# Later weights fetched from the latent attention's block, and broadcast reads of the routing in halves of four experts

## The chip, the core and the metric

The kernel runs on one core of a Trainium2 chip. The metric is the device time of one execution in microseconds. A core has five engines with an instruction queue each: TensorE (PE, matrix products; its weight loads are listed as PEld), VectorE (DVE), ScalarE (ACT), GpSimd (POOL) and SyncE (SP), which here only issues DMAs and waits. All data has to be brought from HBM into the on-chip memory by DMA.

## The reference, cut to what matters

Thirty-two sequences of 256 tokens with 128 features go through eight layers, each added back to x after a layer norm:

```python
x = x + latent_attention(layernorm(x))          # L0, 16 heads, softmax, low rank
x = x + moe_top2(layernorm(x))                  # L0, 8 experts
x = x + linear_attention_small(layernorm(x))
x = x + moe_top2(layernorm(x))                  # the same weights again
x = x + linear_attention_large(layernorm(x))    # L1
x = x + expert_choice_ffn(layernorm(x))
x = x + delta_rule_mixer(layernorm(x))
x = x + expert_choice_ffn(layernorm(x))
```

The change touches what stands between the first norm and the first layer, and the two `moe_top2` layers. Of those the routing matters here:

```python
scores = softmax(xt @ gate_w.T)                 # 8 experts
top_vals, idx = top_k(scores, 2)
for e in range(8):                              # xs = xt * weight of the expert
    h  = silu(xs @ w1[e].T + b1[e])
    x2 = h @ w2[e].T + b2[e]
    x3 = xs @ w3[e].T + b3[e]
    y += x2 * x3 * (idx == e)
y += silu(xt @ sw1.T) * (xt @ sw2.T) @ sw3.T    # shared part
```

Each token is multiplied by the weight of the expert, so every expert needs its weight for each token, laid along the free axis and the same on all 128 partitions.

## The kernel before, in words

x stays on chip for the whole program (64 tiles of 128 tokens). The program is a row of stages. A stage (class `Stage`) owns its buffers and semaphores; in it each engine has an instruction list of its own (`nc.Block()`), and within it the engines meet only through semaphores. At the stage's end GpSimd clears each semaphore of the stage, one instruction per semaphore, and then all five engines meet at a barrier (L80 in the profile). So a stage lasts as long as its slowest engine, SyncE included.

The stages in order are: `load` (x in four parts on SyncE, constants and the first layer's weights "A" on ScalarE), then for each of the eight layers a short stage `finish_stats` (mean and reciprocal deviation of all tiles from the collected statistics: seven VectorE operations, one root on ScalarE, a reciprocal) and the layer's own stages, and `store`.

`finish_stats` takes an argument `on_sync`, a list of instructions for SyncE in its block. For layer 0 this is `fetch_second` (L2704 to L2706): it issues one DMA for each weight of the groups B, C, E and G, that is of all later layers but the expert-choice ones (4 MB in 34 DMAs). For layer 1 it is `wait_second`, which waits until all of them have landed. `fetch_late` and `wait_late` do the same for group F around the large linear attention.

`latent_attention` (L204 on) is the first layer. Its block (L279) has lists for TensorE, ScalarE, GpSimd and VectorE, and none for SyncE. It first multiplies weights together (L284, copied by ScalarE at L459 to L469), then works through 32 sequences: two straight, the rest in a loop.

`top2_ffn` (L788 on) runs twice, as `ffn_b` and `ffn_d`. Three stages prepare: layer norm and gate, softmax, the top two (DVE L818 to L829). The main stage works on 16 groups of 512 tokens, n = 0 to 15. ScalarE copies the transposed routing to `gT` (L981), SyncE writes it to HBM as `route` (L872) and reads it back for each n with the same values to all 128 partitions, into `gB[n % 2]`, 128 x 8 x 512 values (L879). The reads for n = 0 and n = 1 are issued at once; that for a later n waits until the last expert of n-2 has been masked (`masked`), which frees the buffer.

VectorE takes `gB` in two operations per expert: `scale` (L995) makes the scaled tokens xs that TensorE multiplies, and `mask` (L1004). `scale` waits for `gB_in[s]` at expert 0 only. The order on VectorE is written out by hand: `front` does the scales of experts 0 and 1 and the shared part (L1000), then `one` does the scales of 2 and 3, and the scale of expert e+4 follows `second(n, e)` (L1010), the product with expert e's output. TensorE's first expert product of n = 0 (L903) stands behind the shared part's product L1000. n = 0's `front` stands ahead of the loop. A helper, `residual` (L153, L156), adds the result to x and collects the statistics of the next norm.

Of the kernel before, what the change touches and what calls it, by code (L numbers as in the profile page):

```python
# [19 lines left out]
P = 128  # L20
# [149 lines left out]
def finish_stats(sh, name, on_sync=None):  # L170

    nc = sh.nc
    with Stage(nc, name) as st:
        ch = st.chain()
        var_ready, std_ready = st.semaphore("var_ready", 1), st.semaphore("std_ready", 1)
        dm, var = st.sb("dm", [P, sh.tiles]), st.sb("var", [P, sh.tiles])
        with nc.Block() as block:
            s, mean, rstd = sh.stats, sh.mean[:, 0:sh.tiles], sh.rstd[:, 0:sh.tiles]

            if on_sync:  # L180
                block.sync(on_sync)

            @block.vector
            def _(vec):
                c = Chain(vec, ch)
                vec.tensor_tensor(mean, s[:, :, 1], s[:, :, 4], ALU.add)
                vec.tensor_tensor(var[:], s[:, :, 2], s[:, :, 5], ALU.add)
                c.link(vec.tensor_tensor(dm[:], s[:, :, 1], s[:, :, 4], ALU.subtract))
                c.link(vec.tensor_tensor(dm[:], dm[:], dm[:], ALU.mult))
                c.link(vec.tensor_scalar(dm[:], dm[:], 0.25, LN_EPS, ALU.mult, ALU.add))  # L190
                vec.scalar_tensor_tensor(var[:], var[:], 1.0 / D, dm[:], ALU.mult, ALU.add).then_inc(var_ready.sem, 1)
                c.link(vec.tensor_scalar(mean, mean, 0.5, None, ALU.mult))

                vec.wait_ge(std_ready.sem, 1)
                vec.reciprocal(rstd, var[:])

            @block.scalar
            def _(act):

                act.wait_ge(var_ready.sem, 1)  # L200
                act.activation(var[:], var[:], ACT.Sqrt).then_inc(std_ready.sem, 1)


def latent_attention(sh, w):  # L204
# [10 lines left out]
    with Stage(nc, "latent") as st:  # L215
# [61 lines left out]
            return not isinstance(n, int) or n >= 0  # L277

        with nc.Block() as block:  # L279

            @block.tensor
            def _(pe):
# [505 lines left out]
def top2_ffn(sh, w, name):  # L788
# [6 lines left out]
    nc, NE, NS, SH = sh.nc, 8, sh.seqs, 2  # L795
    NI, N2, STEPS = NS // 2, 2 * T, NE + 2
    half = sh.tiles // 2
    TL = min(16, half)
    NB, rows = sh.tiles // TL, NE * TL
    with ExitStack() as ctx:  # L800
# [4 lines left out]
        route = nc.dram_tensor(f"{name}_route", [NB, NE, TL * P], F32, kind="Internal").ap()  # L805
# [29 lines left out]
        with Stage(nc, name) as st:  # L835
            touch, gT = st.sb("touch", [P, 1]), st.sb("gT", [rows, NB, P])
            gB = [st.sb(f"gB{s}", [P, NE, N2]) for s in range(2)]
# [3 lines left out]
            X, H, Z = ([st.ps(f"{n}{j}_ps", 512) for j in range(2)] for n in "xhz")  # L841
            ch = st.chain()
            ready, gT_ps, gT_sb = (st.semaphore(n, 1) for n in ("ready", "gT_ps", "gT_sb"))
            stored, gB_in = st.semaphore("stored", 16), [st.semaphore(f"gB{s}_in", 16) for s in range(2)]
            scaled, masked = st.semaphore("scaled", NE, True), st.semaphore("masked", NE, True)
            x_ps, h_ps, act_done = (st.semaphore(n, STEPS, True) for n in ("x_ps", "h_ps", "act_done"))
            t1_done, down, d_taken = (st.semaphore(n, NE, True) for n in ("t1_done", "down", "d_taken"))
# [3 lines left out]
            def ago(eng, sig, n, m):  # L851

                eng.wait_ge(sig.sem, sig.now(n, m) if m > 0 else sig.last(n, m + sig.per))
# [10 lines left out]
            def tokens(n):  # L864
                return xT_all[:, bass.ds(n * N2, N2)]

            with nc.Block() as block:

                @block.sync
                def _(sync):  # L870
                    sync.wait_ge(gT_sb.sem, 1)
                    sync.dma_start(route.rearrange("n e (t s) -> (e t) n s", s=P), gT[:]).then_inc(stored.sem, 16)  # L872
                    sync.wait_ge(stored.sem, 16)
                    for n in range(NI):
                        if n >= 2:
                            sync.wait_ge(masked.sem, masked.now(n - 2))
                        t = 4 * n
                        src = route[t // TL, :, t % TL * P:t % TL * P + N2]
                        sync.dma_start(gB[n % 2][:], src.unsqueeze(0).broadcast_to([P, NE, N2])).then_inc(gB_in[n % 2].sem, 16)  # L879

                @block.gpsimd
                def _(pool):
# [104 lines left out]
                def _(vec):  # L987
                    c = Chain(vec, ch)

                    def scale(i, s, e):  # L990
                        n = 2 * i + s
                        if e == 0:
                            vec.wait_ge(gB_in[s].sem, gB_in[s].now(i))
                        ago(vec, h_ps, n, e - 1 if e >= 4 else e - 3)
                        vec.scalar_tensor_tensor(xs[:, e % 4, :], gB[s][:, e, :], 0.0, tokens(n), ALU.max, ALU.mult).then_inc(scaled.sem, 1)  # L995

# [854 lines left out]
def delta_rule_mixer(sh, w):  # L1851
# [22 lines left out]
    with Stage(nc, "delta") as st:  # L1874
# [85 lines left out]
        with nc.Block() as block:  # L1960
# [628 lines left out]


LAYERS = [latent_attention, top2_ffn_first, linear_attention_small, top2_ffn_second,
          linear_attention_large, expert_choice_ffn_first, delta_rule_mixer, expert_choice_ffn_second]

# [79 lines left out]
def build(nc, x_in, const_in, weights_in, out):  # L2673
    sh = Shared()
    sh.nc, sh.seqs = nc, x_in.shape[0]
    sh.tiles = x_in.shape[0] * T // P
    with ExitStack() as ctx:
# [26 lines left out]
        def fetch_second(sync):  # L2704
            for k in second:
                sync.dma_start(w[k], weights_in[k]).then_inc(second_sb, 16)  # L2706

        def wait_second(sync):
            sync.wait_ge(second_sb, 16 * len(second))

# [36 lines left out]
                            vec.bn_stats(sh.stats[:, t, :], sh.x[:, t, :])  # L2747

        for n, layer in enumerate(LAYERS):
            finish_stats(sh, f"norm{n}", {0: fetch_second, 1: wait_second, 4: fetch_late, 5: wait_late}.get(n))  # L2750
            layer(sh, w)
            if n == 4:
                until_large.close()

        with Stage(nc, "store") as st:
            stored = st.semaphore("stored", 16)
# [25 lines left out]
```

## Time and profile before

| | us |
|---|---|
| median of 3 runs | 5557.9 |
| lowest and highest | 5546.2, 5559.55 |
| profiled execution, its own time | 5553.46 |
| its span, first to last instruction | 5551.7 |
| TensorE busy | 4805.6 (87%) |
| VectorE busy | 3347.2 (60%) |
| ScalarE busy | 2038.5 (37%) |
| GpSimd busy | 510.6 (9%) |
| mean granted TensorE clock | 0.946 of full speed |

The profile is of one execution. "Idle before" in its rows is the time in which an engine had nothing to run ahead of an instruction, with what released it. SPq is SyncE's queue and PEq TensorE's; an engine released by "PEq L80" came through the barrier at a stage's end. SyncE's DMA issues appear as rows at the time of the issue, not of the transfer. A timeline row merges neighbouring instructions of one kind, and its second number then is the time from the first's start to the last's end. GB/s is what all DMA queues moved.

### The profile page before, as it was taken

The numbers are of one execution on the slowest core, as the hardware profiler recorded it, in microseconds if no ns is written. First come the engines' busy times: TensorE is split into PE (matmuls) and PEld (weight loads), VectorE is DVE, ScalarE is ACT, GpSimd is POOL, SyncE is SP. The second block draws the span as 40 slices with busy tenths as digits, with TensorE's granted clock in tenths as the row PEclk, the third lists the DMA queues.
The fourth block names the chain that finished last, engine by engine and source line by source line (L and its number), as shares of the span: only waits on it lengthen the run. The fifth ranks groups of instructions, "written<-read, shape, count | busy, mean of one in ns | idle before, by whom it ended". The sixth has DMA issues, their size and how long they took to land. (4 is left out here: it accounts for less than half of the span.)

```text
span 5551.7 us, 148110 instructions
## 1 busy us (share of the span) xinstructions
PE 4805.6 (87%) x59944; PEld 3212.1 (58%) x60008; DVE 3347.2 (60%) x6454; ACT 2038.5 (37%) x3690; POOL 510.6 (9%) x458
## 2 busy tenths in 40 slices
PE   5999959989869999999999969987887787766997
PEld 2555524446634458888888847874444444434786
DVE  4655568878868865555555554444665566665444
ACT  2444434446634434444444432221222222222222
POOL 2444400002200000000000000001111111110000
PEclk9999979999989999999999989998998999987999
DMA  2000013410034420000000000001000000000001
GB/s 78 0 0 0 0 50 81 81 33 0 0 63 76 76 61 0 0 0 0 0 0 0 0 1 0 0 0 27 17 17 20 20 20 20 20 11 1 0 0 30
DMA packets 72596, 111.33 MB, mean 20 GB/s; under 512 B 7280, under 2 KB 36176, under 8 KB 71888
## 3 DMA queue, kind: packets, MB, share of 16 engines
q1 hardware_dynamic: 71552, 105.63, 9.2%
q8 instruction: 290, 4.75, 0.4%
q10 hardware_dynamic: 720, 0.67, 0.0%
q14 instruction: 34, 0.28, 0.0%
HBM read 82.07 MB, written 4.72 MB: 16 GB/s over the span
## 5 line engine op out<-in xcount | busy, mean ns | idle before, releaser
L1547 DVE SCALAR_TENSOR_TENSOR large_f<-large_qk_ps,large_e 128x512 f32<-128x512 f32 x257 | 177.8, 692 | 437.5 <-ACT large_e L1507 437.5
L1394 PE MATMUL large_o_ps<-large_v,large_A 128*128 128x65 f32 x3072 | 395.6, 278 | 4.1
L1394 PEld LDWEIGHTS large_o_ps<-large_v,large_A 128*128 128x128 f32 x3072 | 362.1, 191 | 38.3 <-issue 10.8
L499 ACT ACTIVATE latent_probs<-latent_ring 128x1024 f32<-128x1024 f32 x192 | 186.1, 1021 | 222.5 <-PE latent_ring L386 222.5
L1558 DVE TENSOR_TENSOR large_A<-large_scores,large_mask 128x768 f32<-128x768 f32 x256 | 242.9, 949 | 7.3 <-PE large_scores L1394 7.3
L584 DVE TENSOR_REDUCE latent_part<-latent_ring 128x8 f32<-128x1024 f32 x132 | 154.9, 1215 | 149.0 <-PE latent_ring L362 149.0
L2016 PE MATMUL delta_wide_bank<-delta_xT,delta_wtap 128*128 128x512 f32 x408 | 214.2, 656 | 30.2 <-DVE delta_outs L2406 19.5
L1394 PE MATMUL large_scores<-large_f 64*128 64x256 f32 (+1 forms) x2048 | 238.2, 349 | 0.0
L1505 ACT ACTIVATE large_neg<-large_qk_ps 128x512 f32<-128x512 f32 x257 | 153.4, 597 | 217.6 <-PE large_qk_ps L1394 217.6
L1394 PEld LDWEIGHTS large_scores<-large_f 64*128 64x128 f32 x2048 | 181.3, 186 | 86.1 <-issue 74.3
L1516 ACT COPY large_yT<-large_yT_ps 128x256 f32<-128x256 f32 x256 | 95.3, 372 | 357.1 <-PE large_yT_ps L1455 357.1
L1724 PE MATMUL ffn_f_h_ps<-ffn_f_xin,weights_in_turn 128*128 128x128 f32 x1024 | 153.7, 296 | 27.3 <-DVE ffn_f_selp L1807 26.5
L1724 PE MATMUL ffn_h_h_ps<-ffn_h_xin,weights_in_turn 128*128 128x128 f32 x1024 | 150.7, 292 | 27.3 <-DVE ffn_h_selp L1807 26.5
L542 POOL TENSOR_SCALAR_AFFINE_SELECT latent_probs<-latent_probs 128x1024 f32<-128x1024 f32 x128 | 142.3, 1136 | 348.5 <-ACT latent_probs L499 346.2
L1507 ACT ACTIVATE large_e<-large_neg 128x512 f32<-128x512 f32 x257 | 161.8, 630 | 8.1
L2016 PE MATMUL delta_wide_bank<-delta_prod,G_midd 128*32 128x512 f32 x952 | 151.3, 681 | 8.2 <-DMA delta_prod<-delta_v_f 4.8
L1394 PE MATMUL large_qk_ps<-large_xT,large_wqp 128*128 128x256 f32 x514 | 156.5, 386 | 1.3 <-DVE large_f L1547 0.8
L1724 PEld LDWEIGHTS ffn_f_h_ps<-ffn_f_xin,weights_in_turn 128*128 128x128 f32 x1024 | 132.9, 203 | 41.4 <-issue 31.7
L1823 DVE COPY ffn_f_selT<-ffn_f_selT_ps 128x256 f32<-128x256 f32 x128 | 54.3, 425 | 167.2 <-PE ffn_f_selT_ps L1730 161.9
L408 PEld LDWEIGHTS latent_out_ps<-latent_probs,latent_v_pad 128*32 128x32 f32 x3072 | 95.7, 109 | 102.4 <-POOL latent_probs L542 76.1
L1724 PEld LDWEIGHTS ffn_h_h_ps<-ffn_h_xin,weights_in_turn 128*128 128x128 f32 x1024 | 129.7, 199 | 41.4 <-issue 31.7
L1394 PE MATMUL large_qk_ps<-large_xT,large_wkp 128*128 128x256 f32 x514 | 153.3, 380 | 0.0
(501 smaller groups left out, 11120.1 us busy)
## 6 DMA issues: line engine op xcount, KB each, us to landing
ffn_b_gB<-ffn_b_route SPq DMA_DIRECT2D x16, 2048.0 KB, 15.4
ffn_d_gB<-ffn_d_route SPq DMA_DIRECT2D x16, 2048.0 KB, 15.8
delta_prod<-delta_v_f SPq DMA_DIRECT2D x272, 70.0 KB
weights_in_turn<-F_w_dram SPq DMA_DIRECT2D x2, 2048.0 KB, 11.0
out_dram<-x SPq DMA_DIRECT2D x1, 4096.0 KB, 15.9
consts<-const_dram ACTq DMA_DIRECT2D x1, 514.5 KB, 3.6
weights_in_turn<-B_w1T_dram SPq DMA_DIRECT2D x1, 512.0 KB, 3.8
weights_in_turn<-B_w3T_dram SPq DMA_DIRECT2D x1, 512.0 KB, 4.6
```

The costliest lines, as they stand in the source:

```text
L408: ins = pe.matmul(O[32 * (g % 4):32 * (g % 4) + 32, at:at + 128], v_pad[s][:, tk, GROUPS * SLOT * t + SLOT * g:GROUPS * SLOT * t + SLOT * ...
L499: act.activation(probs[u][:, 8 * p:8 * p + 8, :], pair(T_SLOT[u][p]), ACT.Exp, scale=SCALE).then_inc(expd.sem, 1)
L542: pool.affine_select(at, at, [[0, 8], [1, P]], ALU.is_ge, 0.0, base=0, channel_multiplier=-1).then_inc(masked.sem, 1)
L584: ins = vec.tensor_reduce(out, pair(S_SLOT[u][p]).rearrange("p (j r) t -> p j r t", r=4), AX.X, ALU.max)
L1394: return pe.matmul(out, lhsT, rhs, start=start, stop=stop, **k)
L1505: act.activation(neg[:, p % 2, :], QK[:], ACT.Relu, scale=-1.0).then_inc(neg_ready.sem, 1)
L1507: act.activation(e[:, p % 2, :], neg[:, p % 2, :], ACT.Exp, scale=-1.0).then_inc(elu_in.sem, 1)
L1516: act.copy(yT[:, p % 2, :], YT[:, 0:T]).then_inc(turned_sb.sem, 1)
L1547: vec.scalar_tensor_tensor(f[:, p % 2, :], QK[:], 0.0, e[:, p % 2, :], ALU.max, ALU.add).then_inc(f_ready.sem, 1)
L1558: vec.tensor_tensor(A[:, p % 2].rearrange("p a (b t) -> p a b t", b=3), S[:, 1024 * (p % 2):1024 * (p % 2) + 1024].rearrange("p (a b t) -> ...
L1724: ins = pe.matmul(H[e % 2][:, P * m:P * m + P], w["F_w1"][:, w0:w0 + P], xin[:, :, e, :], start=True, stop=True)
L2016: return pe.matmul(out, lhsT, rhs, start=start, stop=stop, skip_group_check=True)
```

## The change

It has two parts. The SyncE list `fetch_second` is taken out of the first `finish_stats` and placed, through `sh.on_sync`, as the SyncE list of the latent attention's block; its 34 DMAs and their order are the same. And in `top2_ffn` each read of the routing becomes two, experts 0 to 3 and experts 4 to 7, each with its own semaphore; `scale` waits for the first at expert 0 and for the second at expert 4. Each of the two runs of `top2_ffn` has four such semaphores in place of two.

```diff
--- before.py
+++ after.py
@@ -277,6 +277,8 @@
             return not isinstance(n, int) or n >= 0
 
         with nc.Block() as block:
+            if sh.on_sync:
+                block.sync(sh.on_sync)
 
             @block.tensor
             def _(pe):
@@ -841,7 +843,7 @@
             X, H, Z = ([st.ps(f"{n}{j}_ps", 512) for j in range(2)] for n in "xhz")
             ch = st.chain()
             ready, gT_ps, gT_sb = (st.semaphore(n, 1) for n in ("ready", "gT_ps", "gT_sb"))
-            stored, gB_in = st.semaphore("stored", 16), [st.semaphore(f"gB{s}_in", 16) for s in range(2)]
+            stored, gB_in = st.semaphore("stored", 16), [[st.semaphore(f"gB{s}_in{q}", 16) for q in range(2)] for s in range(2)]
             scaled, masked = st.semaphore("scaled", NE, True), st.semaphore("masked", NE, True)
             x_ps, h_ps, act_done = (st.semaphore(n, STEPS, True) for n in ("x_ps", "h_ps", "act_done"))
             t1_done, down, d_taken = (st.semaphore(n, NE, True) for n in ("t1_done", "down", "d_taken"))
@@ -875,8 +877,10 @@
                         if n >= 2:
                             sync.wait_ge(masked.sem, masked.now(n - 2))
                         t = 4 * n
-                        src = route[t // TL, :, t % TL * P:t % TL * P + N2]
-                        sync.dma_start(gB[n % 2][:], src.unsqueeze(0).broadcast_to([P, NE, N2])).then_inc(gB_in[n % 2].sem, 16)
+                        for q in range(2):
+                            e = slice(NE // 2 * q, NE // 2 * q + NE // 2)
+                            src = route[t // TL, e, t % TL * P:t % TL * P + N2]
+                            sync.dma_start(gB[n % 2][:, e, :], src.unsqueeze(0).broadcast_to([P, NE // 2, N2])).then_inc(gB_in[n % 2][q].sem, 16)
 
                 @block.gpsimd
                 def _(pool):
@@ -989,8 +993,9 @@
 
                     def scale(i, s, e):
                         n = 2 * i + s
-                        if e == 0:
-                            vec.wait_ge(gB_in[s].sem, gB_in[s].now(i))
+                        if e % (NE // 2) == 0:
+                            sig = gB_in[s][2 * e // NE]
+                            vec.wait_ge(sig.sem, sig.now(i))
                         ago(vec, h_ps, n, e - 1 if e >= 4 else e - 3)
                         vec.scalar_tensor_tensor(xs[:, e % 4, :], gB[s][:, e, :], 0.0, tokens(n), ALU.max, ALU.mult).then_inc(scaled.sem, 1)
 
@@ -2705,6 +2710,8 @@
             for k in second:
                 sync.dma_start(w[k], weights_in[k]).then_inc(second_sb, 16)
 
+        sh.on_sync = fetch_second
+
         def wait_second(sync):
             sync.wait_ge(second_sb, 16 * len(second))
 
@@ -2747,7 +2754,7 @@
                             vec.bn_stats(sh.stats[:, t, :], sh.x[:, t, :])
 
         for n, layer in enumerate(LAYERS):
-            finish_stats(sh, f"norm{n}", {0: fetch_second, 1: wait_second, 4: fetch_late, 5: wait_late}.get(n))
+            finish_stats(sh, f"norm{n}", {1: wait_second, 4: fetch_late, 5: wait_late}.get(n))
             layer(sh, w)
             if n == 4:
                 until_large.close()
```

## Rows read from the trace of the kernel before

**Rows 1.** The page of the profile: the span.

```profile
span 5551.7 us, 148110 instructions
```

**Rows 2.** Timeline, 23 to 42 us: start, duration, engine, line, operation, count, idle before.

```profile
23.72 0.36 SPq L2706 DMA_DIRECT2D weights_in_turn<-B_gateT_dram  x1
...
25.55 0.55 DVE L195 RECIPROCAL rstd<-norm_var 128x64 f32<-128x64 f32 x1 [0.29 <-ACT norm_var L201]
...
40.28 0.74 SPq L2706 DMA_DIRECT2D G_wo<-G_wo_dram  x1
...
41.91 0.36 DVE L619 TENSOR_REDUCE latent_lane<-consts 128x1 f32<-128x4 f32 x4 [15.81 <-PEq L80]
```

**Rows 3.** Timeline, first mixture stage: issue of two reads, last operation before the wait.

```profile
763.91 1.00 SPq L879 DMA_DIRECT2D ffn_b_gB<-ffn_b_route  x2
...
765.23 0.60 ACT L955 ACTIVATE ffn_b_hz<-ffn_b_h_ps 128x512 f32<-128x512 f32 x1 [1.12 <-PE ffn_b_h_ps L905]
```

**Rows 4.** Timeline of VectorE from the reads' landing.

```profile
779.06 1.29 DVE L995 SCALAR_TENSOR_TENSOR ffn_b_xs<-ffn_b_gB,ffn_b_xT_all 128x512 f32<-128x512 f32 x2 [20.71 <-DMA ffn_b_gB<-ffn_b_route]
...
788.35 0.75 DVE L1010 SCALAR_TENSOR_TENSOR ffn_b_ysum<-ffn_b_z_ps,weights_in_turn,ffn_b_t 128x512 f32<-128x512 f32 x1 [0.41 <-PE ffn_b_z_ps L910]
789.02 0.68 DVE L995 SCALAR_TENSOR_TENSOR ffn_b_xs<-ffn_b_gB,ffn_b_xT_all 128x512 f32<-128x512 f32 x1
...
807.84 1.28 DVE L995 SCALAR_TENSOR_TENSOR ffn_b_xs<-ffn_b_gB,ffn_b_xT_all 128x512 f32<-128x512 f32 x2
...
834.55 1.29 DVE L995 SCALAR_TENSOR_TENSOR ffn_b_xs<-ffn_b_gB,ffn_b_xT_all 128x512 f32<-128x512 f32 x2
```

**Rows 5.** Waits of VectorE for the reads: us in total, times, longest.

```profile
DVE ffn_d_xs L995 <- DMA ffn_d_gB<-ffn_d_route: 20.8, 1, 20.8
```

**Rows 6.** Timeline: end of the second statistics stage and start of the next.

```profile
702.04 0.55 DVE L195 RECIPROCAL rstd<-norm_var 128x64 f32<-128x64 f32 x1 [0.29 <-ACT norm_var L201]
...
703.35 0.22 DVE L674 SCALAR_TENSOR_TENSOR ffn_b_gate_nmr<-mean,rstd 128x64 f32<-128x64 f32 x1 [0.76 <-PEq L80]
```

**Rows 7.** Windows: length in us, busy per engine, granted clock, DMA share, GB/s.

```profile
42.00:44.00 2.00, 1.66 (x6) 0.98 (x6) 1.74 (x6) 0.30 (x2) 2.00 (x5) 1.00 1.04 357
44.00:46.00 2.00, 1.36 (x4) 0.68 (x4) 0.00 (x0) 0.55 (x4) 1.46 (x17) 1.00 0.27 59
```

**Rows 8.** DMA queues, 20 to 80 us, all that moved: packets, MB, share.

```profile
q1 hardware_dynamic: 4704, 5.89, 33.4%
```

**Rows 9.** Timeline of TensorE: two equal projections in the latent block's opening.

```profile
72.28 1.13 PE L284 MATMUL latent_front_ps<-latent_xT,latent_wq 128*128 128x256 f32 x2
73.24 0.60 PE L284 MATMUL latent_front_ps<-latent_xT,latent_wk 128*128 128x256 f32 x2
```

**Rows 10.** Tile gB, first mixture stage: landing times of the sixteen reads.

```profile
DMA to landing us min/median/max: 14.9/15.4/26.9
```

**Rows 11.** Second mixture stage: the reads' landing times.

```profile
DMA to landing us min/median/max: 15.2/15.8/27.8
```

**Rows 12.** Windows around the reads and the idle TensorE.

```profile
764.00:772.00 8.00, 1.19 (x3) 0.19 (x1) 0.00 (x0) 0.70 (x2) 0.00 (x0) 0.84 0.41 135
770.00:779.00 9.00, 0.00 (x0) 0.00 (x0) 0.00 (x0) 0.00 (x0) 0.00 (x0) 0.50 0.67 181
781.00:785.00 4.00, 3.99 (x5) 1.85 (x6) 2.45 (x4) 0.78 (x2) 0.00 (x0) 0.50 0.52 152
787.00:791.00 4.00, 4.00 (x11) 1.76 (x10) 2.81 (x5) 2.28 (x4) 0.00 (x0) 1.00 0.26 88
```

**Rows 13.** Timeline: end of the first mixture stage, start of statistics.

```profile
1211.16 0.49 DVE L156 BATCH_NORM_STATS2 stats<-x 128x6 f32<-128x128 f32 x2
1213.57 0.27 DVE L186 TENSOR_TENSOR mean<-stats 128x64 f32<-128x64 f32 x1 [1.92 <-PEq L80]
```

**Rows 14.** Timeline of the load stage: statistics behind two parts of x, 1 MB each.

```profile
12.44 3.19 DVE L2747 BATCH_NORM_STATS2 stats<-x 128x6 f32<-128x128 f32 x16 [0.87 <-DMA x<-x_dram]
...
16.06 3.19 DVE L2747 BATCH_NORM_STATS2 stats<-x 128x6 f32<-128x128 f32 x16 [0.42 <-DMA x<-x_dram]
```

## Prediction, made before the changed kernel was run

> **What bounds the kernel now.** I read the page first, then the places that the diff touches as timelines, then the waits and the windows there. The profiled execution took 5553.46 us, 1.76 us over its span [rows 1]; the median of the three runs shown is 5557.9, so the profile lies 4.4 us below it. The program is a row of stages with barriers between them, so each stage counts with whatever ends last in it, and a gain at one place is a gain of the whole unless the next stage takes it back. The share of busy time (TensorE 87%) says nothing about the two places changed, since both are stretches in which TensorE stands still.
>
> Place one is the first statistics stage. VectorE ends its last operation at 25.55 + 0.55 = 26.10 us. SyncE is still issuing: its first weight goes out at 23.72, the last is issued until 40.28 + 0.74 = 41.02. The latent block starts on VectorE at 41.91 after 15.81 us idle, released by the barrier [rows 2]. So 34 issues at (41.02 - 23.72) / 34 = 0.51 us each, which nothing needs for 650 us, set the length of this stage.
>
> Place two is the start of each mixture stage. Two reads of 2 MB are issued from 763.91 on; the last operation of any engine before the wait starts at 765.23 [rows 3]; VectorE starts at 779.06, after 20.71 us idle, behind the first read [rows 4]. The second mixture stage is the same with 20.8 us [rows 5].
>
> **Part one, the fetch moved.** The stage then ends with VectorE. What a statistics stage costs between VectorE's end and the next stage is seen in the second one, which issues no DMA: 702.04 + 0.55 = 702.59 to 703.35, 0.76 us [rows 6]. The latent block thus starts at 26.10 + 0.76 = 26.86 in place of 41.91: 15.05 us less.
>
> What the 34 issues then cost: they run on SyncE from 26.9 to about 44.2. SyncE has no other work in that block, and nobody in it waits for SyncE before its end some 650 us later; the weights are wanted in the statistics stage behind it, which has the wait. The queue holds nothing behind them. So the issues are hidden by the latent block itself. The new overlap is that of the transfers: the DMA engines were filled to the end of the fetch, and in the block's first 4 us still ran at 1.04 and 0.27 of their capacity [rows 7]. With the change they fill the first 20 us. The block takes nothing by DMA. What it could want from the DMA engines is its instructions, but between 20 and 80 us the only queue that moved anything was that of the data [rows 8]: no instruction page was fetched until 38 us into the block, and by then (65 us in the new time) the weights are in. I set this overlap at nothing. Its bound is TensorE's clock in the opening: of two equal projections the one at 72.28 takes 1.13 us and the one at 73.24 takes 0.60 [rows 9], so TensorE is at its lower level (1.2 GHz) for the first 31 us of the block. If that ended at the same moment of the program as before instead of the same moment of the block, 15 us more would run at half speed, of which TensorE is busy some four fifths and half is lost: 6 us at most if all of it is on the path, to which I add some 4 us for slower operations beside transfers. Below nothing: if the clock came 3 us sooner, 1 to 2 us. Part one: -15.05, between -17 and -5.
>
> The Trainium skill (Runtime: NRT & Kernel Launch, section Instruction fetch mechanics) says that each sequencer fetches its instructions through a DMA queue of its own, and that a taken branch outside what it holds waits for a page. That speaks against putting 4 MB of transfers over a stage's entry. In this trace no page is fetched there at all, so by the rule the sum stays as it is.
>
> **Part two, halves of four experts.** How long is a read? In the first mixture stage the first lands 14.9 us after its issue and the slowest, the one issued second, 26.9 [rows 10]. Its issue is about 0.6 us later (the two issues span 1.00 us [rows 3], and one takes 0.36 [rows 2]), so it lands at 763.9 + 0.6 + 26.9 = 791.4, 12.6 us behind the first (778.8). A read therefore holds the queue for 12.6 us and has 14.9 - 12.6 = 2.3 us around it. In the second stage: 15.2 and 27.8 [rows 11], so 27.8 + 0.6 - 15.2 = 13.2 us and 2.0.
>
> Half the bytes need half the queue time if rows of 2 KB to 128 partitions go as before: 6.3 and 6.6 us. The first half lands 6.3 and 6.6 us sooner. A second reading: between 764 and 772 us 135 GB/s moved, 1.08 MB [rows 12], so half of the first read was through 8.1 us after its issue; my sum has 8.6. VectorE's scales start at 772.8, TensorE, which waits for them, at 774.7 in place of 781.
>
> Is the second half late? It lands at 778.8, or at 781.1 if its 2.3 us don't overlap the first's. It is wanted at expert 4's scale, which stood at 789.02, 9.96 us behind expert 0's [rows 4], so at 782.7: 1.6 to 3.9 us to spare. The reads for n = 1 land by 791 to 796 and are wanted at 807.84 - 6.3 = 801.5. In the loop a read is wanted 26.71 us after the last (807.84 to 834.55) [rows 4] and takes 15.4; even with 2.3 us more for the second half it stays hidden. SyncE issues 16 DMAs more in each stage, each behind an issue it made anyway, and it has only waits behind them.
>
> The new wait on VectorE at expert 4 is met when it is reached. Expert 0's scale at 807.84, which has such a wait more, and expert 4's at 789.02 both start at the end of the operation before them (for the latter 788.35 + 0.75) without an idle gap, so I take nothing; 32 waits at the price of one semaphore instruction (0.07 us, below) would be 2.3.
>
> TensorE's clock: between 770 and 779 it was at its lower level, 0.50, before that at the full one at least in part (0.84 over 764 to 772). From 781 to 785 it is still 0.50, and 1.00 from 787 on [rows 12]. It has thus fallen well before 774.7, and the first products stay slow. If it had not, some 5 us of products at half speed would take half: 2.5 us more gained at each stage.
>
> Two more semaphores are cleared at the end of each of the two stages. That stage's end to the next stage's start takes 1213.57 - 1211.65 = 1.92 us for 19 semaphores [rows 13], against 0.76 for 3: 0.07 us each, 4 clears, +0.3 us.
>
> The bounds of a half: two 1 MB parts of x arrive 3.62 us apart (12.44 and 16.06) [rows 14], so a half can't well take less than 3.6: 9.0 us gained at each stage. At the other end the halves don't land apart: nothing. I take 6.3 and 6.6, since this is the same transfer in the same shape.
>
> The Trainium skill (DMA: Bandwidth & Descriptors, section Anatomy of one DMA) has each DMA cost about 2.0 us plus bytes at 436 GB/s. The fixed part agrees with the 2.3 us here. The rate doesn't: by it 2 MB would need 6.8 us where 14.9 were measured, so the rows decide. As an estimate from that page, a half would land 2.4 us sooner and both stages give 4.8 us.
>
> **Sum.** -15.05 - 6.3 - 6.6 + 0.3 = -27.65 us. On the profiled execution 5553.5 - 27.65 = 5525.8; on the median 5557.9 - 27.65 = 5530.2. I forecast 5530.
>
> **Rivals.**
> One: the halves land together, because their packets are spread over the same engines and interleave. Against it: the first of two 2 MB reads issued together landed in 14.9 us, no later than one alone (15.4). Then only -15.05 + 0.3 remains: 5543.
>
> Two: the latent block gives the gain back, by the clock or because the entry waits for SyncE after all. Against it: in the first statistics stage VectorE worked beside SyncE's issues. Kept are part two and the clears, -12.6: 5545.
>
> Three, slower than before: a half takes as long as a whole. All 128 partitions read the same few rows in HBM, and with four experts in place of eight the reads meet on half as many. Two halves at 14.9 us are 29.8 us of queue for each n, over the 26.71 us of an iteration, and VectorE waits for each: 3.1 us x 28 iterations = 87, less the 14.75 of part one: 5557.9 + 72 = 5630. It decides from the point where a half holds the queue for more than 13.4 us; to make the kernel 0.3% slower it needs some 14. For it speaks that the reads move 135 GB/s while x came at 1 MB in 3.6 us, so something other than bytes limits them; against it that each partition's piece per expert stays a 2 KB row.
>
> Four, bytes at x's speed and the rest fixed: a half saves only the 3.62 us that 1 MB of x takes [rows 14], at each stage. 5557.9 - 15.05 - 7.24 + 0.3 = 5536. The trace speaks against it, with half the bytes through only by 772. The page's formula above is of this kind; its 4.8 us would give 5538.
>
> **How the numbers follow.** Forecast 0.80 (its own range 5519 to 5541: the runs before spread from 5546.2 to 5559.55, and the halves may give up to 18 together), rival one 0.07, two 0.04, three 0.02, four 0.04, others 0.03. About 0.3%, 17 us, is what a measurement of this kernel tells from no change, so "faster" is below 5541. That holds the forecast nearly whole and rival four, and a part of the others: 0.85. Same: rivals one and two, 0.12. Slower: 0.03. The range goes from 5518 (5546.2 less the sum) to 5544, to take in rival one.
>
> **What would show it.** Right: the latent block starts at about 26.9 us, with the weight issues beside its first 17 us; VectorE's wait for the reads is 14.4 and 14.2 us in place of 20.7 and 20.8; no wait of over 1 us for a read at expert 4; iterations still 26.7 us; the latent block as long as before within 3 us. Wrong: waits for the reads in the loop (rival three), a start at 26.9 but an end of the latent block less than 12 us sooner (rival two), waits of 20 us at the stage's start (rival one). The forecast would also fail if the two second halves come more than 4 us after the first halves' work is done.

## The result, and the profile after

The changed kernel took 5531.2 us in the median of six runs (5524.4 to 5533.7). The kernel before, with three more runs beside it, now has a median of 5553.6. The ratio is 0.9954, 95% interval 0.9939 to 0.9969: 0.46% faster, 25.5 us of that median. The profiled execution took 5531.36 us, 22.1 less than the profiled one of before.

The page of the changed kernel:

```profile
span 5529.6 us, 148150 instructions
...
PE 4809.7 (87%) x59944; PEld 3218.6 (58%) x60008; DVE 3341.8 (60%) x6454; ACT 2039.1 (37%) x3690; POOL 511.9 (9%) x458
...
q1 hardware_dynamic: 72064, 105.63, 8.1%
```

The span is 22.1 us shorter; TensorE's busy time is the same within 4 us, and what the data queue moved (105.63 MB) is the same. So no work went: idle time did.

Timeline of the changed kernel, 24 to 45 us (columns as in rows 2):

```profile
26.72 0.55 DVE L195 RECIPROCAL rstd<-norm_var 128x64 f32<-128x64 f32 x1 [0.29 <-ACT norm_var L201]
...
27.98 0.36 SPq L2711 DMA_DIRECT2D weights_in_turn<-B_gateT_dram  x1
...
28.03 0.36 DVE L621 TENSOR_REDUCE latent_lane<-consts 128x1 f32<-128x4 f32 x4 [0.76 <-PEq L80]
...
44.30 0.43 SPq L2711 DMA_DIRECT2D G_wo<-G_wo_dram  x1
```

This answers [rows 2]. VectorE's last operation of the statistics stage ends at 27.27, and the latent block starts 0.76 us later, after 0.76 us idle in place of 15.81. SyncE's first weight goes out at the same moment as the block's first operations, and the last one at 44.30, inside the block. Windows over the block's opening:

```profile
28.00:30.00 2.00, 1.75 (x6) 1.10 (x6) 1.83 (x6) 0.19 (x2) 2.00 (x5) 1.00 0.34 41
30.00:40.00 10.00, 4.91 (x12) 2.64 (x12) 0.60 (x2) 4.66 (x15) 1.58 (x17) 1.00 1.03 308
40.00:48.00 8.00, 5.28 (x18) 2.32 (x18) 0.80 (x1) 2.01 (x9) 4.03 (x5) 1.00 1.04 322
```

This answers [rows 7]: the DMA engines are now full (1.03, 1.04) for 18 us beside TensorE, VectorE and ScalarE at work. Between 28 and 65 us the data queue was the only one that moved anything, so no instruction page met these transfers. Timeline of VectorE at the next statistics stage's start, before and after:

```profile
700.26 0.27 DVE L186 TENSOR_TENSOR mean<-stats 128x64 f32<-128x64 f32 x1 [2.46 <-PEq L80]
...
685.01 0.27 DVE L186 TENSOR_TENSOR mean<-stats 128x64 f32<-128x64 f32 x1 [2.46 <-PEq L80]
```

TensorE's two equal projections of the opening (answers [rows 9]):

```profile
57.35 0.70 PE L286 MATMUL latent_front_ps<-latent_xT,latent_wq 128*128 128x256 f32 x2
57.89 0.59 PE L286 MATMUL latent_front_ps<-latent_xT,latent_wk 128*128 128x256 f32 x2
```

Both are fast some 29 us into the block; before, the first of them was still slow 30 us into it, and the second fast at 31. So the point from which the projections are fast moved with the block. The granted clock does not follow their durations here. Windows around the projections, first the kernel before, then the changed one:

```profile
72.00:74.00 2.00, 1.84 (x8) 1.03 (x4) 1.62 (x2) 0.13 (x1) 0.00 (x0) 1.00 0.00 0
...
56.00:58.00 2.00, 2.00 (x11) 0.80 (x8) 0.53 (x1) 0.00 (x0) 0.00 (x0) 0.76 0.00 0
```

Before, it was 1.00 in every window from 42 to 76 us, beside slow projections and fast ones; in the changed kernel it was 1.00 up to 50, 0.50 from 50.5 to 56.5 and 1.00 from 57 to 60. What made the first projections slow at a granted clock of 1.00 stays open.

From the block's first operation on VectorE to the next statistics stage it is 685.01 - 28.03 = 656.98 us; before it was 700.26 - 41.91 = 658.35.

The mixture stages. Waits of VectorE for the reads (answers [rows 4, 5]):

```profile
DVE ffn_d_xs L1000 <- DMA ffn_d_gB<-ffn_d_route: 15.1, 1, 15.1
DVE ffn_b_xs L1000 <- DMA ffn_b_gB<-ffn_b_route: 15.1, 1, 15.1
```

15.1 us in each in place of 20.7 and 20.8. SyncE's issues in the first mixture stage, and below the landing times of its 32 reads (answers [rows 3, 10]):

```profile
749.53 3.39 SPq L883 DMA_DIRECT2D ffn_b_gB<-ffn_b_route  x4
```

and VectorE from there:

```profile
759.06 1.29 DVE L1000 SCALAR_TENSOR_TENSOR ffn_b_xs<-ffn_b_gB,ffn_b_xT_all 128x512 f32<-128x512 f32 x2 [15.10 <-DMA ffn_b_gB<-ffn_b_route]
...
768.53 0.75 DVE L1015 SCALAR_TENSOR_TENSOR ffn_b_ysum<-ffn_b_z_ps,weights_in_turn,ffn_b_t 128x512 f32<-128x512 f32 x1 [0.58 <-PE ffn_b_z_ps L914]
769.20 0.68 DVE L1000 SCALAR_TENSOR_TENSOR ffn_b_xs<-ffn_b_gB,ffn_b_xT_all 128x512 f32<-128x512 f32 x1
...
788.02 1.28 DVE L1000 SCALAR_TENSOR_TENSOR ffn_b_xs<-ffn_b_gB,ffn_b_xT_all 128x512 f32<-128x512 f32 x2
...
814.73 0.68 DVE L1000 SCALAR_TENSOR_TENSOR ffn_b_xs<-ffn_b_gB,ffn_b_xT_all 128x512 f32<-128x512 f32 x1
```

The landing times of the reads:

```profile
DMA to landing us min/median/max: 9.5/14.8/25.1
```

The first half lands 9.5 us after its issue. The stage's first read in the kernel before, issued at 763.91, took 15.1:

```profile
ffn_b_gB<-ffn_b_route SPq DMA_DIRECT2D x1, 2048.0 KB, 15.1
```

Expert 4's scale, at 769.20, again stands right behind the operation before it (768.53 + 0.75) and waits for nothing: the second half had landed at 765. In the loop a group still takes 814.73 - 788.02 = 26.71 us. TensorE's clock around the start (answers [rows 12]):

```profile
757.00:759.00 2.00, 0.00 (x0) 0.00 (x0) 0.00 (x0) 0.00 (x0) 0.00 (x0) 0.50 0.43 135
761.00:765.00 4.00, 3.99 (x5) 1.85 (x6) 2.45 (x4) 0.78 (x2) 0.00 (x0) 0.50 0.82 210
768.00:772.00 4.00, 4.00 (x11) 1.80 (x10) 2.94 (x5) 1.85 (x4) 0.00 (x0) 1.00 0.69 150
```

TensorE's level is 0.50 before it starts and in its first products, and 1.00 once it has worked some microseconds, as before: the shorter pause did not keep it up. The end of the stage (answers [rows 13]):

```profile
1193.89 0.27 DVE L186 TENSOR_TENSOR mean<-stats 128x64 f32<-128x64 f32 x1 [2.06 <-PEq L80]
```

2.06 us idle in place of 1.92: the two more clears.

Where the 22.1 us of the two profiled executions lie, from the start of each statistics stage (first VectorE operation) to the next:

| stretch | before, us | after, us | difference |
|---|---|---|---|
| start to first statistics | 23.78 | 24.94 | +1.16 |
| first statistics to the latent block's start | 18.13 | 3.09 | -15.04 |
| latent block to second statistics | 658.35 | 656.98 | -1.37 |
| first mixture | 513.31 | 508.88 | -4.43 |
| small linear attention | 305.00 | 305.00 | 0 |
| second mixture | 513.98 | 507.91 | -6.07 |
| large linear attention | 1167.92 | 1167.92 | 0 |
| first expert choice | 533.80 | 532.47 | -1.33 |
| delta rule mixer | 1269.69 | 1273.45 | +3.76 |
| last expert choice and store | 547.74 | 548.96 | +1.22 |

The first mixture within itself: from the second statistics to the first issue of a read +0.87, from there to VectorE's first scale -5.62 (763.91 to 779.06 before, 749.53 to 759.06 now), from there to the next statistics +0.32.

### The profile page after: what moved, and what is told of

The parts are those of the page before. It is cut to its first block and busy times, and to the rows that moved or that the text cites. A ratio compares the mean times of both kernels' runs of the same rounds, so it can differ in the third digit from the quotient of the medians.

```text
span 5529.6 us, 148150 instructions
## 1 busy us (share of the span) xinstructions
PE 4809.7 (87%) x59944; PEld 3218.6 (58%) x60008; DVE 3341.8 (60%) x6454; ACT 2039.1 (37%) x3690; POOL 511.9 (9%) x458
## 3 DMA queue, kind: packets, MB, share of 16 engines
q1 hardware_dynamic: 72064, 105.63, 8.1%
## 5 line engine op out<-in xcount | busy, mean ns | idle before, releaser
L2021 PEld LDWEIGHTS delta_chain_bank<-delta_Q,delta_Vt 32*32 32x32 f32 x8192 | 85.7, 108 | 118.2 <-issue 117.0
```

What stands on the lines that cost most here:

```text
L2021: return pe.matmul(out, lhsT, rhs, start=start, stop=stop, skip_group_check=True)
```

## The experiments

My theory after the result: the two parts are independent, part one is the issue time of 34 DMAs and nothing else, part two is the landing time of the first half, and what else moved is the spread between executions. The rivals are in the expectations.

**Each part alone.** `fetch_only` is the kernel before with

```diff
+            if sh.on_sync:
+                block.sync(sh.on_sync)
...
+        sh.on_sync = fetch_second
...
-            finish_stats(sh, f"norm{n}", {0: fetch_second, 1: wait_second, ...
+            finish_stats(sh, f"norm{n}", {1: wait_second, ...
```

> Part one alone: the 34 weight loads are issued in the latent block, the reads of the routing stay whole. Theory (the two parts are separate and each gives what its own wait shows): the first statistics stage shrinks from 18.1 to 3.1 us, VectorE's waits for the reads stay at 20.7 and 20.8 us, the time is that of before less 15 us, ratio 0.9973. Rival (the latent block takes a part back while the transfers run beside its opening): the start is as early, but from there to the next statistics stage takes more than the 658.4 us of before, and the gain is under 12 us.

Measured 5536.3 us, ratio 0.9972 (0.9960 to 0.9984); expected 0.9973. Timeline of VectorE in `fetch_only`, the last statistics operation and the block's first:

```profile
25.85 0.55 DVE L195 RECIPROCAL rstd<-norm_var 128x64 f32<-128x64 f32 x1 [0.29 <-ACT norm_var L201]
27.16 0.36 DVE L621 TENSOR_REDUCE latent_lane<-consts 128x1 f32<-128x4 f32 x4 [0.76 <-PEq L80]
```

and its wait for the first read:

```profile
DVE ffn_b_xs L997 <- DMA ffn_b_gB<-ffn_b_route: 21.1, 1, 21.1
```

The gain of part one is there whole and the wait of part two is untouched. From 27.16 to the second statistics (685.83) it took 658.67 us, 0.3 more than before: nothing is taken back.

`halves_only` is the other half of the diff, with `{0: fetch_second, 1: wait_second, ...` as before.

> Part two alone: halves of four experts, the weight loads issued in the first statistics stage as before. Theory: VectorE's waits are 15.1 us as in the changed kernel, the mixture stages are 5.6 and 5.7 us shorter less 0.15 for the clears, the time is that of before less 11 us, ratio 0.9980. Rival (the miss of 5 us against the forecast lies in the halves, which cost something later in the stage): the mixture stages from the statistics before to those after shrink by under 4 us each.

Measured 5544.3 us, ratio 0.9980 (0.9971 to 0.9989); expected 0.9980. Waits of VectorE in `halves_only`:

```profile
DVE ffn_b_xs L998 <- DMA ffn_b_gB<-ffn_b_route: 15.1, 1, 15.1
DVE ffn_d_xs L998 <- DMA ffn_d_gB<-ffn_d_route: 14.8, 1, 14.8
```

The mixture stages are 507.01 and 506.86 us long, 6.3 and 7.1 less than before. In `half_fetch` and `fetch_late` below, which have the same halves, they took 506.9 to 507.1 us, so the 508.88 of the changed kernel's one profiled execution is at the high end: of the difference, 0.7 to 0.9 us lie ahead of its first read, where these kernels do not differ. The rival (something in the halves costs later in the stage) falls. The two parts' ratios, 0.9972 and 0.9980, multiply to 0.9952; the whole change has 0.9954. They add up.

**How part one works.** `half_fetch` leaves 17 of the 34 in the statistics stage:

```diff
+        def fetch_first_half(sync):
+            for k in second[:len(second) // 2]:
+                sync.dma_start(w[k], weights_in[k]).then_inc(second_sb, 16)
+
         def fetch_second(sync):
-            for k in second:
+            for k in second[len(second) // 2:]:
...
+{0: fetch_first_half, 1: wait_second, ...
```

> The changed kernel with 17 of the 34 weight loads issued in the first statistics stage again, 17 in the latent block. Theory (the stage lasted as long as the issues, 0.51 us each): from its start to the latent block's it takes 17 x 0.51 + 0.9 = 9.5 us in place of 3.1, the time is that of the changed kernel plus 6.4 us. Rival (the stage was held by the landing of transfers or by the list as such): 3.1 or 18 us.

Measured 5537.3 us, ratio 0.9965 (0.9952 to 0.9978). Timeline of `half_fetch`:

```profile
23.68 0.27 DVE L186 TENSOR_TENSOR mean<-stats 128x64 f32<-128x64 f32 x1 [0.91 <-PEq L80]
...
31.46 0.59 SPq L2711 DMA_DIRECT2D E_wv<-E_wv_dram  x1
32.89 0.33 SPq L2715 DMA_DIRECT2D E_wo<-E_wo_dram  x1
32.94 0.36 DVE L621 TENSOR_REDUCE latent_lane<-consts 128x1 f32<-128x4 f32 x4 [6.94 <-PEq L80]
```

SyncE's last issue in the statistics stage ends at 32.05, and VectorE starts the block 0.89 us later. The stage took 32.94 - 23.68 = 9.26 us to the block's start, 9.5 was expected. The length follows the number of issues; the transfers' landing does not hold it, since the load issued at 31.46 was still on its way at 32.94 (it landed 8.9 us after its issue).

`fetch_late` holds the 34 issues back until the loop runs:

```diff
-            if sh.on_sync:
-                block.sync(sh.on_sync)
+            @block.sync
+            def _(sync):
+                sync.wait_ge(xhat_ready.sem, 10)
+                sh.on_sync(sync)
```

> The changed kernel with the 34 loads held back in the latent block until its tenth sequence is normalised, some 150 us in, so that they run beside the steady loop. Theory (neither the opening nor the loop feels the transfers): from the latent block's start to the next statistics stage 657 us as in the changed kernel, within 1.5 us, and the same time. Rival (the transfers slow the opening, where instructions and a table are loaded): that stretch is 3 us or more shorter.

Measured 5530.1 us, ratio 0.9946 (0.9928 to 0.9964). In the trace of `fetch_late` the block's first VectorE operation, the first weight's issue (SyncE; at 203, not at the 180 that I had in mind) and the next statistics stage:

```profile
28.06 0.36 DVE L623 TENSOR_REDUCE latent_lane<-consts 128x1 f32<-128x4 f32 x4 [0.75 <-PEq L80]
...
203.09 0.36 SPq L2713 DMA_DIRECT2D weights_in_turn<-B_gateT_dram  x1
...
686.36 0.27 DVE L186 TENSOR_TENSOR mean<-stats 128x64 f32<-128x64 f32 x1 [2.46 <-PEq L80]
```

686.36 - 28.06 = 658.30 us with the opening free of transfers, 656.98 with them in it. So neither the opening nor the loop feels them by more than executions differ: all eleven profiled executions, of the kernels of this document, gave 657.0 to 658.7, wherever the transfers stood. The 1.4 us between the executions of before and after lie within that.

**How part two works.** `quarters` reads two experts at a time:

```diff
-                        for q in range(2):
-                            e = slice(NE // 2 * q, NE // 2 * q + NE // 2)
+                        for q in range(4):
+                            e = slice(NE // 4 * q, NE // 4 * q + NE // 4)
...
-                        if e % (NE // 2) == 0:
-                            sig = gB_in[s][2 * e // NE]
+                        if e % (NE // 4) == 0:
+                            sig = gB_in[s][4 * e // NE]
```

> The changed kernel with each read of the routing in four, two experts each. Theory (a read is 3.9 us of fixed time and 5.6 us for each MB, reads follow one another in the queue): the first quarter lands 6.7 us after its issue, VectorE waits 12.3 us in place of 15.1, a second wait of about 0.6 us stands at expert 2 because the second quarter is due 2.4 us behind the first and comes 2.8 us behind; 2.2 us less for each stage, 4 to 5 us less than the changed kernel. Rival (each further read pays its own issue of 0.5 us or more on SyncE, whose third and fourth issue took 0.7 and 1.7 us, and its own fixed time): the first quarter lands at 7 us or later, waits of over 2 us come at experts 2 and 4, and the time is that of the changed kernel or above.

Measured 5517.2 us, ratio 0.9931 (0.9917 to 0.9944). SyncE in `quarters`, eight issues in a row:

```profile
748.83 10.12 SPq L883 DMA_DIRECT2D ffn_b_gB<-ffn_b_route  x8
```

and VectorE:

```profile
754.42 1.29 DVE L1000 SCALAR_TENSOR_TENSOR ffn_b_xs<-ffn_b_gB,ffn_b_xT_all 128x512 f32<-128x512 f32 x2 [11.15 <-DMA ffn_b_gB<-ffn_b_route]
...
758.66 1.29 DVE L1000 SCALAR_TENSOR_TENSOR ffn_b_xs<-ffn_b_gB,ffn_b_xT_all 128x512 f32<-128x512 f32 x2 [1.76 <-DMA ffn_b_gB<-ffn_b_route]
```

The first quarter landed after 5.6 us, sooner than my 6.7; VectorE waits 11.15 us and then 1.76 for the second quarter at expert 2. Even so the stage is 503.85 us long, 5.0 less than in the changed kernel's execution and 3.0 to 3.3 less than in the three others with halves. The stretch that shrank is the one between the first issue and the first scale (5.6 us in place of 9.5 to 9.7). From the first scale to the end it took 434.63 us, and 433.6 to 435.0 in the others, so the second wait costs no more than this spread. That TensorE, at its lower level then (granted clock 0.50 from 756 to 760), still has the first two experts to work off would explain it, which no run tests. Of the rival it is true that the issues stretch: the eight take 10.1 us, 1.5 to 1.9 us each from the fourth on. SyncE alone feels that.

`contig` changes how the routing lies in HBM:

```diff
-        signed = keep("signed", [P, NB, NE, TL])
-        route = nc.dram_tensor(f"{name}_route", [NB, NE, TL * P], ...
+        signed = keep("signed", [P, NB, TL // 4, NE, 4])
+        route = nc.dram_tensor(f"{name}_route", [NB, TL // 4, NE, 4 * P], ...
...
+                        for q in range(TL // 4):
+                            t = slice(n * TL + 4 * q, n * TL + 4 * q + 4)
+                            ins = vec.scalar_tensor_tensor(signed[:, b * (NB // 2) + n, q]...
...
-                            src = route[t // TL, e, t % TL * P:t % TL * P + N2]
+                            src = route[t // TL, t % TL // 4, e, :]
```

> The changed kernel with the routing laid out in HBM so that the four experts of a half lie side by side: each partition reads one run of 8 KB in place of four of 2 KB. The packing into that layout takes eight small VectorE operations in place of two, twice per stage (about 1.5 us more on the path). Theory A (the reads are slow because of their short runs): a half lands like a 1 MB part of x, whose parts came 3.6 us apart, so at 3.9 + 3.6 = 7.5 us after the issue in place of 9.5, and the four halves together in 15 to 18 us in place of 26. Theory B (the reads are slow because 128 partitions read the same few KB of HBM): the halves land as before at 9.5, 15, 21, 25 us and the time is that of the changed kernel plus up to 3 us.

Measured 5520.1 us, ratio 0.9931 (0.9917 to 0.9944). VectorE's first scale in `contig`:

```profile
754.72 1.29 DVE L1001 SCALAR_TENSOR_TENSOR ffn_b_xs<-ffn_b_gB,ffn_b_xT_all 128x512 f32<-128x512 f32 x2 [10.42 <-DMA ffn_b_gB<-ffn_b_route]
```

and the landing times of its reads:

```profile
DMA to landing us min/median/max: 4.2/6.5/12.3
```

The first half lands 4.8 us after its issue, and the four halves of the stage's start at 4.8, 7.3, 9.8 and 13.6 us, where the changed kernel has 9.5, 15.4, 22.0 and 26.8. That is sooner even than theory A had it, 7.5 us for the first and 15 to 18 for the four. So 1 MB holds the queue for (13.6 - 4.8) / 3 = 2.9 us in place of (26.8 - 9.5) / 3 = 5.8. What the DMA queues moved in the stretch of these four reads, first the changed kernel (749.5 to 777), then `contig` (749.5 to 765), in 40 slices each, with the packets:

```profile
GB/s 0 69 194 167 161 161 71 71 164 149 167 122 179 131 173 167 179 161 125 173 158 349 375 286 244 167 188 167 92 167 143 188 122 77 155 164 137 122 42 0
DMA packets 2113, 4.21 MB, mean 153 GB/s; under 512 B 64, under 2 KB 64, under 8 KB 2112
```

and `contig`:

```profile
GB/s 0 0 0 275 63 275 381 381 507 402 359 360 529 359 423 465 444 381 402 486 444 402 381 507 402 402 402 529 359 402 85 0 21 21 21 0 0 0 0 0
DMA packets 578, 4.21 MB, mean 272 GB/s; under 512 B 65, under 2 KB 65, under 8 KB 65
```

The same 4.2 MB go in 2113 packets at some 160 GB/s (350 for a short while) or in 578 at some 400. Theory B, that 128 partitions reading the same few KB are the limit, falls: they still do.

`contig_quarters` and `contig_whole` have this layout with four reads and with one.

> The layout with side by side experts and four reads of two experts for each group of tokens. Theory (1 MB now takes 2.2 us of queue behind some 2.6 us of fixed time): the first quarter lands 3.7 us after its issue, VectorE waits 9.3 us in place of 10.4, no second wait, 2 us less than with halves in this layout, near 5518 us. Rival (the fixed time and SyncE's issues of 0.4 to 0.5 us each now set the landing): the first quarter lands at 4.5 us or later and nothing is gained or some us are lost.

> The layout with side by side experts and one read of all eight for each group, as in the kernel before; fetch moved. Theory (run length sets the speed, the split only brings the first part forward): the read lands 4.8 + 2.2 = 7.0 us after its issue, VectorE waits 12.5 us, 4 to 5 us more than with halves in this layout. Rival (the splitting is what sped the reads up): it lands at 9 us or later.

Measured 5521.9 us, ratio 0.9932 (0.9918 to 0.9945), and 5525.5 us, ratio 0.9946 (0.9933 to 0.9960). VectorE's wait in the first mixture, in `contig_quarters`:

```profile
DVE ffn_b_xs L1001 <- DMA ffn_b_gB<-ffn_b_route: 9.6, 1, 9.6
```

and in `contig_whole`:

```profile
DVE ffn_b_xs L998 <- DMA ffn_b_gB<-ffn_b_route: 12.9, 1, 12.9
```

The first read lands after 4.0, 4.8 and 7.3 us with four, two and one. So in this layout the split in two still brings 2.5 us per stage, and the split in four 0.8 more, which the whole kernel's time does not show. The whole read at 7.3 us is the theory's (7.0); the splitting did not speed the reads up.

`padded` keeps the layout of the changed kernel and moves the experts' rows from 8 KB to 12 KB apart:

```diff
-        route = nc.dram_tensor(f"{name}_route", [NB, NE, TL * P], ...
+        route = nc.dram_tensor(f"{name}_route", [NB, NE, TL * P + 8 * P], ...
...
-                    sync.dma_start(route.rearrange("n e (t s) -> (e t) n s", s=P), gT[:])...
+                    for e in range(NE):
+                        out = route[:, e, 0:TL * P].rearrange("n (t s) -> t n s", s=P)
+                        sync.dma_start(out, gT[TL * e:TL * e + TL]).then_inc(stored.sem, 16)
```

> The changed kernel with the experts' rows in HBM 12 KB apart in place of 8 KB; the runs stay 2 KB long and not side by side. The routing is written by eight DMAs in place of one, about 3 us more ahead of the reads. Theory (the length of a run sets the speed): the first half lands 9.5 us after its issue and the four in 26 us, as in the changed kernel. Rival (the distance of the rows, a power of two, did it, and the side by side layout cured that): the first half lands at 6 us or sooner.

One execution: 5528.2 us, one of the kernel before beside it 5559.0, too few for an interval, so only its trace is read here. Landing times of the first mixture's reads in `padded`:

```profile
DMA to landing us min/median/max: 5.6/8.7/14.9
```

and what its DMA queues moved from 750.3 to 768:

```profile
GB/s 0 0 69 296 384 347 324 218 181 375 324 208 143 218 259 231 190 194 245 301 361 398 417 403 417 412 393 417 370 361 389 306 208 102 28 28 19 0 0 0
DMA packets 2114, 4.22 MB, mean 238 GB/s; under 512 B 64, under 2 KB 64, under 8 KB 2112
```

The first half lands after 6.4 us, the four at 6.4, 10.2, 12.9 and 16.7, with as many packets as in the changed kernel (2114). 1 MB holds the queue for (16.7 - 6.4) / 3 = 3.4 us. The rival is right in the main, though its 6 us were not reached, and the length of the runs is not what made `contig` fast: of the 5.8 us, 2.4 go with the distance of the rows, and only 0.5 more with runs of 8 KB side by side. `padded` also writes the routing by eight DMAs in place of one, 2.6 us more ahead of the reads, and that write was not tried with rows 8 KB apart. But the reads in the loop, over 160 us behind the write, differ as well. One first half each, issued at 917.27 in the changed kernel and at 914.07 in `padded`:

```profile
ffn_b_gB<-ffn_b_route SPq DMA_DIRECT2D x1, 1024.0 KB, 9.7
...
ffn_b_gB<-ffn_b_route SPq DMA_DIRECT2D x1, 1024.0 KB, 5.6
```

The next two iterations gave 9.7 and 9.6 us against 6.6 and 6.1, and `contig` has 4.6 to 4.7 there. A write still under way is thus not what slows the reads.

The Trainium skill (DMA: Bandwidth & Descriptors, section Latency and other measured facts) has copies slow down where the rows of the partitions lie a large power of two apart, measured from 512 KiB to 8 MiB, and come back to full speed with 4 KiB added to a distance of 4 MiB. These runs agree in kind at 8 KB, in another pattern, where every partition reads the same rows: the same 4 KB of padding brought the four reads from 26.8 to 16.7 us. Why the distance matters, no run here shows.

**The version that is faster than both.** `contig` and `quarters` both stand at 0.9931 of the kernel before, some 12 us under the changed kernel by this ratio; their intervals (up to 0.9944) and the changed kernel's (from 0.9939) overlap a little. The stretches show where: the mixture stages are 504.2 and 502.0 us in `contig`, 503.9 and 503.4 in `quarters`, and 506.9 to 508.9 in the four executions with halves in the old layout. That is 6.6 to 10.5 us less for the two stages together, so a part of the 12 us may be spread.

## Why the prediction was right, and where it was not

The forecast was 5530 us from a median of 5557.9 and a sum of -27.65 us; measured were 5531.2, and -22.1 us between the two profiled executions. The direction, the mechanism and the two places were right. That 5530 and 5531.2 lie so close is in part luck: the median that the forecast started from, 5557.9, came down to 5553.6 with three more runs, and from there the same sum gives 5526.0. Step by step:

- **Part one, -15.05.** Right: -15.04 in the profile, and 0.9972 alone (15.5 us). The 0.76 us between VectorE's end and the next stage, taken from [rows 6], came as it stood there. That 34 issues cost 0.51 us each and set the stage is shown by `half_fetch`.
- **The overlap of the transfers with the latent block's opening, nothing.** Right within what one execution can tell: 658.35 before, 656.98 after, 658.67 and 658.30 in `fetch_only` and `fetch_late`. Equal projections became fast with the block, at 57 us and not at 73. Two readings behind the bound of this step were wrong. I took the slow projection for TensorE's lower level over the block's first 31 us, from durations alone, but the granted clock from 42 to 76 us was 1.00. And TensorE was busy 17.84 of the 30 us from 42 to 72, three fifths and not four. The sum did not use either.
- **Part two, -6.3 and -6.6.** Mis-sized: it gave -5.62 and -5.63, 1.65 us less in all. The step that failed is the queue time of a read, 12.6 and 13.2 us, which I took from the distance of two landings while both reads were in flight. Half of it went into the sum. A part of it is a misreading: the 14.9 us of [rows 10] is the least of sixteen reads, and the stage's first one, issued at 763.91, took 15.1. The second was issued 0.43 us behind it and not 0.6, so the landings lay 12.2 us apart, and half of that is 6.1. The rest lies in the method: a half took 9.5 us where the whole took 15.1, so half the bytes were worth 5.6 us, and 3.9 us stand around a read and not 2.3. (The next half landed 5.9 us behind the first.) My second reading, 1.08 MB through 8.1 us after the issue [rows 12], had no time from the last byte to VectorE's start; the 9.5 measured would leave 1.4 us for that. I also said that the 2.3 us agreed with the fixed 2.0 us of the Trainium skill (DMA: Bandwidth & Descriptors, section Anatomy of one DMA — SWDGE (gpsimd) path). With 3.9 us they don't agree, and that page's fit is for DMAs issued from GpSimd, while these are issued from SyncE.
- **Second half hidden, new wait free, loop unchanged.** Right: no wait at expert 4, 26.71 us per group.
- **TensorE still slow at the restart.** Right, 0.50 from 761 to 765.
- **Clears, +0.3.** Right: 0.14 at the first mixture's end, where I had two clears at 0.07.
- **What the sum did not have** is the spread between executions, and that made the rest of the difference between -27.65 and -22.1. The delta rule mixer took 3.76 us more, but over eleven profiled executions of kernels that don't differ there it took from 1263.1 to 1276.6 us. The start to the first statistics took from 23.6 to 25.0. None of them followed the change. For the measure of the change the ratio of the medians is the better one: 25.5 us, of which the interval holds 17 to 34.

Rivals: one (halves land together) and two (part one given back) fell with `halves_only` and `fetch_only`. Three (a half takes as long as a whole) fell too, with 9.5 us against 15.1, but one sentence in it was right, that something other than bytes limits the reads. Four (bytes at x's speed, the rest fixed) was wrong in this layout, and close to what `contig` made of it: there 1 MB holds the queue for 2.9 us.

## What to carry to other kernels

In a program of stages with barriers look at what the queue that only issues DMAs still has to do when the computing engines are through: here 34 issues of 0.5 us set a stage, and moving them into a long stage that does not use the queue gave them back whole. Where engines wait for a broadcast read at a stage's start, ask first why the read is slow, then whether its first part can come alone: laying the rows side by side brought the landing of the first read from 15.1 us after its issue to 7.3, halving the read brought it to 9.5, and the two together to 4.8.

## What the runs showed of the hardware that I had not expected

- A read of 2 KB runs to 128 partitions depends on how far apart the rows lie in HBM: four of 1 MB landed in 26.8 us with rows 8 KB apart, 16.7 with 12 KB (where the routing was also written by eight DMAs), 13.6 with the rows side by side (then in runs of 8 KB).
- An issue on SyncE takes 0.36 to 0.5 us while the queue is short, and up to 1.9 us once some reads are ahead of it (eight in 10.1 us in `quarters`), with the side by side layout 0.33 to 0.8 for all eight of `contig_quarters`.
- Reads issued together are not simply one behind the other: around the landing of the second half and the start of the third, which reads the next group's tokens, the queues of the changed kernel moved up to 375 GB/s (764 to 766 us), against some 160 else. Between the first half and the second, of the same group, there is no such rise (127 and 195 GB/s from 758 to 760).
